# Block copies by halves on VectorE or ScalarE, with new engine orders, in a pseudo-inverse stage

## What was changed

The lists of all five engines are replaced by new ones. The steps `XTbd`, `Sbd`, `Sbd1`, `T3bd` and `ZTbd` give way to half steps (`XTbd0`, `XTbd1`, `Sbd0`, ... `ZTbd1`), each with its own waits and its own increment, and each stands in DVE's list or in ACT's. The new lists hold 165 halves on DVE (XTbd 6, Sbd 58, T3bd 54, ZTbd 47) and 123 on ACT (XTbd 10, Sbd 38, T3bd 42, ZTbd 33). By group: items 0 to 3 have 76 on DVE and 68 on ACT, items 4 to 7 have 89 on DVE and 55 on ACT. DVE's list grows from 528 to 597 steps and ACT's from 408 to 435; PE's 288, POOL's 24 and SP's 26 stay, in another order. The items of the first group now stand in the order 0, 1, 2, 3 (before: 0, 2, 1, 3), those of the second in the order 4, 5, 6, 7 (before: 4 and 6 first). The arithmetic of each step stays the same.

```diff
-        dve_steps = listed("""st0.0 st1.0 st3.0 st2.0 mv.0 st0.2 st1.2 pw.0 st3.2 st2.2 mv.2 st0.1 stl.0 pw.2 mvl.0 st1.1 xl.0
...
+        dve_steps = listed("""st1.0 st2.0 st3.0 st0.0 mv.0 st1.1 st2.1 pw.0 st3.1 st0.1 stl.0 mv.1 mvl.0 xl.0 pw.1 st1.2 st2.2
...
+            ZTlo.0.0 Zlo.0.0 ZTbd0.1.0 sum.3 gcol.2 rcp.3 st2.6 Slo.1.0 T2lo.0.1 Sbd1.1.0 X.3 rs.3 Z0lo.2
+            ZT0lo.2 T3lo.0.1 ZTbd0.0.2 T3bd1.0.1 T3bd0.0.1 st2.4 T2lo.1.0 XTlo.3 Zlo.0.1 ZTlo.0.1 cs.3 Slo.0.2
...
+        COPIES = {"XTbd": (XT_bd, ST_d), "Sbd": (ST_bd, ST_d), "T3bd": (ST_bd, ST_d), "ZTbd": (ZT_bd, ZT_d)}
+
+        def half(name, n):
+
+            dst, src = COPIES[name[:-1]]
+            j = int(name[-1])
+            r = slice(j * HALF, (j + 1) * HALF)
+            return dst[n % GR][r, :, :, j * M:(j + 1) * M], src[n % GR][r, :, :, :]
+
+        def source_low(name, *key):
+
+            if name[:-1] == "ZTbd":
+                return of(dve_steps, "ZTlo", key[0] - 1, key[1]) if key[0] else of(dve_steps, "ZT0lo", key[1])
+            return of(dve_steps, {"XTbd": "XTlo", "Sbd": "Slo", "T3bd": "T3lo"}[name[:-1]], *key)
+
+        def copied(eng, name, *key):
+
+            for j in "01":
+                k = (name + j, *key)
+                if k in place[id(act_steps)]:
+                    eng.wait_ge(p_act, of(act_steps, *k))
+                elif k in place[id(pool_steps)]:
+                    eng.wait_ge(p_pool, of(pool_steps, *k))
+                else:
+                    eng.wait_ge(p_dve, of(dve_steps, *k))
...
-            def blocks(dst, src, halves=range(2)):
-
+            def copy_half(name, *key):
                 act.wait_ge(p_zero, 3 * GR)
-                for j in halves:
-                    r = slice(j * HALF, (j + 1) * HALF)
-                    ins = sc.activation(dst[r, :, :, j * M:(j + 1) * M], src[r, :, :, :], ACT.Copy)
-                ins.then_inc(p_act, 1)
...
+                act.wait_ge(p_dve, source_low(name, *key))
+                to, src = half(name, key[-1])
+                sc.activation(to, src, ACT.Copy).then_inc(p_act, 1)
...
             def step_ZThi(it, n):
-                act.wait_ge(p_act, of(act_steps, "ZTbd", it, n))
+                copied(act, "ZTbd", it, n)
                 high("ZT", it, n, ZT_d, pb[n % GR][0], 0.25 / SS)
...
-            def blocks(lo_key, dst, src, halves=range(2)):
-
+            def copy_half(name, *key):
                 dve.wait_ge(p_zero, 3 * GR)
-                done(*lo_key)
...
+                dve.wait_ge(p_dve, source_low(name, *key))
+                to, src = half(name, key[-1])
+                v.tensor_copy(to, src).then_inc(p_dve, 1)
...
             def step_Z(it, n):
                 s = n % GR
-                pe.wait_ge(p_dve, of(dve_steps, "T3bd", it, n))
-                pe.wait_ge(p_act, of(act_steps, "ZTbd", it, n))
+                copied(pe, "T3bd", it, n)
+                copied(pe, "ZTbd", it, n)
                 product(pb[s][1], ZT_bd[s], ST_d[s]).then_inc(p_pe, 1)
 
             def step_ZT(it, n):
                 s = n % GR
-                pe.wait_ge(p_dve, of(dve_steps, "T3bd", it, n))
+                copied(pe, "T3bd", it, n)
                 product(pb[s][0], ST_bd[s], ZT_d[s]).then_inc(p_pe, 1)
```

More of the change, by code:

```diff
@@ new lines, in sandwich @@
+        pe_steps = listed("""pool.0 lT.0 pool.1 qk.0 logits.0 lT.1 qk.1 pool.2 logits.1 flip.0 lT.2 qk.2 sums.0 flip.1 g.0
+            logits.2 pool.3 sums.1 S.0.0 lT.3 g.1 T2.0.0 qk.3 flip.2 T3.0.0 S.0.1 logits.3 sums.2 Z.0.0 ZT.0.0
+            g.2 T2.0.1 S.1.0 T3.0.1 T2.1.0 flip.3 S.0.2 Z.0.1 ZT.0.1 T3.1.0 S.1.1 sums.3 Z.1.0 ZT.1.0 T2.0.2
+            T2.1.1 g.3 S.2.0 T3.0.2 T3.1.1 T2.2.0 S.0.3 Z.0.2 ZT.0.2 T3.2.0 Z.1.1 ZT.1.1 S.1.2 T2.0.3 Z.2.0
+            ZT.2.0 S.2.1 T3.0.3 T2.1.2 S.3.0 T3.1.2 T2.2.1 T2.3.0 Z.0.3 ZT.0.3 T3.2.1 T3.3.0 Z.1.2 ZT.1.2 S.1.3
+            Z.3.0 ZT.3.0 Z.2.1 ZT.2.1 S.2.2 T2.1.3 S.4.0 S.3.1 T3.1.3 T2.2.2 T2.4.0 T2.3.1 T3.2.2 T3.4.0 Z.1.3
+            ZT.1.3 T3.3.1 Z.2.2 Z.4.0 ZT.4.0 ZT.2.2 S.2.3 Z.3.1 ZT.3.1 S.5.0 S.3.2 S.4.1 T2.2.3 T2.5.0 T2.3.2
+            T3.2.3 T2.4.1 T3.5.0 T3.3.2 Z.2.3 T3.4.1 ZT.2.3 ZT.5.0 Z.4.1 pool.4 S.3.3 Z.3.2 ZT.4.1 ZT.3.2 lT.4
+            S.5.1 T2.3.3 S.4.2 qk.4 T2.5.1 T3.3.3 T2.4.2 logits.4 T3.5.1 T3.4.2 Z.3.3 ZT.3.3 ZT.5.1 S.4.3 Z.4.2
+            ZT.4.2 pool.5 S.5.2 T2.4.3 lT.5 T2.5.2 T3.4.3 flip.4 T3.5.2 qk.5 Z.4.3 ZT.4.3 sums.4 ZT.5.2 S.5.3
+            pool.6 logits.5 T2.5.3 lT.6 g.4 T3.5.3 qk.6 flip.5 S.0.4 ZT.5.3 logits.6 sums.5 pool.7 g.5 lT.7
+            T2.0.4 qk.7 flip.6 T3.0.4 S.0.5 sums.6 logits.7 T2.0.5 g.6 Z.0.4 ZT.0.4 flip.7 T3.0.5 S.1.4 sums.7
+            S.0.6 g.7 Z.0.5 ZT.0.5 T2.0.6 T2.1.4 S.0.7 S.1.5 T3.0.6 T3.1.4 T2.0.7 T2.1.5 Z.0.6 ZT.0.6 T3.0.7
+            T3.1.5 S.1.6 Z.1.4 ZT.1.4 Z.0.7 ZT.0.7 S.2.4 T2.1.6 S.1.7 Z.1.5 T2.2.4 ZT.1.5 T3.1.6 T2.1.7 T3.2.4
+            S.2.5 Z.1.6 T3.1.7 ZT.1.6 T2.2.5 Z.2.4 S.2.6 Z.1.7 ZT.1.7 T3.2.5 ZT.2.4 S.2.7 T2.2.6 S.3.4 Z.2.5
+            ZT.2.5 T2.2.7 T3.2.6 S.3.5 T2.3.4 T3.2.7 Z.2.6 ZT.2.6 T3.3.4 T2.3.5 S.3.6 Z.2.7 ZT.2.7 T3.3.5 Z.3.4
+            ZT.3.4 S.3.7 T2.3.6 S.4.4 Z.3.5 ZT.3.5 T2.3.7 T3.3.6 S.4.5 T2.4.4 T3.3.7 Z.3.6 ZT.3.6 T2.4.5 T3.4.4
+            Z.3.7 ZT.3.7 T3.4.5 S.4.6 Z.4.4 ZT.4.4 S.4.7 T2.4.6 Z.4.5 S.5.4 T2.4.7 T3.4.6 ZT.4.5 T3.4.7 T2.5.4
+            S.5.5 Z.4.6 ZT.4.6 Z.4.7 ZT.4.7 T3.5.4 S.5.6 S.5.7 T2.5.5 ZT.5.4 T3.5.5 T2.5.7 T2.5.6 T3.5.7 ZT.5.5
+            T3.5.6 ZT.5.7 ZT.5.6""")
@@ L255, in sandwich @@
+        pool_steps = listed("""qbd.0 qbd.1 qbd.2 gXT.0 gX.0 gXT.1 gX.1 qbd.3 gXT.2 gX.2 gXT.3 gX.3 qbd.4 qbd.5 gXT.4 gX.4 qbd.6
+            gXT.5 gX.5 qbd.7 gXT.6 gX.6 gXT.7 gX.7""")
+        sp_steps = listed("""x.0 x.1 x.2 x.3 lmout.0 x.4 x.5 x.6 lmout.1 lmout.2 lmout.3 ztout.0 x.7 ztout.1 lmout.4 ztout.2
+            lmout.5 lmout.6 ztout.3 lmout.7 early.0 early.1 ztout.4 ztout.5 ztout.7 ztout.6""")
         place = {id(steps): {k: n + 1 for n, k in enumerate(steps)} for steps in (pe_steps, act_steps, dve_steps, pool_steps)}
@@ L841, in step_Shi @@
                 high("S", it, n, ST_d, pb[n % GR][0], SS / (XS * ZS))
-            def step_Sbd1(it, n):
-                act.wait_ge(p_dve, of(dve_steps, "Slo", it, n))
-                blocks(ST_bd[n % GR], ST_d[n % GR], [1])
-            def step_ZTbd(it, n):
-                act.wait_ge(p_dve, of(dve_steps, "ZTlo", it - 1, n) if it else of(dve_steps, "ZT0lo", n))
-                blocks(ZT_bd[n % GR], ZT_d[n % GR])
             def step_T2hi(it, n):
@@ L860, in step_ZThi @@
             def step_ZThi(it, n):
[L861 removed]
+                copied(act, "ZTbd", it, n)
                 high("ZT", it, n, ZT_d, pb[n % GR][0], 0.25 / SS)
             step = {"ln": step_ln, "rstd": step_rstd, "xlT": step_xlT, "ql": step_ql, "kl": step_kl, "lm": step_lm,
[L865 to L866 removed]
+                    "exp": step_exp, "XT": step_XT, "XThi": step_XThi, "Z0hi": step_Z0hi, "ZT0hi": step_ZT0hi,
+                    "Shi": step_Shi, "T2hi": step_T2hi, "T3hi": step_T3hi, "Zhi": step_Zhi,
                     "ZThi": step_ZThi}
             for key in act_steps:
[L869 removed]
+                if key[0][:-1] in COPIES:
+                    copy_half(*key)
+                else:
+                    step[key[0]](*key[1:])
             act.wait_ge(p_pool, len(pool_steps))
@@ L1116, in low @@
                                        op0=ALU.mult, op1=ALU.subtract).then_inc(p_dve, 1)
-            def blocks(lo_key, dst, src, halves=range(2)):
+            def copy_half(name, *key):
                 dve.wait_ge(p_zero, 3 * GR)
-                done(*lo_key)
-                for j in halves:
-                    r = slice(j * HALF, (j + 1) * HALF)
-                    ins = v.tensor_copy(dst[r, :, :, j * M:(j + 1) * M], src[r, :, :, :])
-                ins.then_inc(p_dve, 1)
+                dve.wait_ge(p_dve, source_low(name, *key))
+                to, src = half(name, key[-1])
+                v.tensor_copy(to, src).then_inc(p_dve, 1)
             def step_cs(n):
@@ L1165, in step_Slo @@
                 low(("Shi", it, n), ST_d[n % GR], pm(pb[n % GR][0]), SS / (XS * ZS))
-            def step_Sbd(it, n):
-                blocks(("Slo", it, n), ST_bd[n % GR], ST_d[n % GR], [0])
             def step_T2lo(it, n):
@@ L1174, in step_T3lo @@
                 low(("T3hi", it, n), ST_d[n % GR], pm(pb[n % GR][0]), 1.0 / SS)
-            def step_T3bd(it, n):
-                blocks(("T3lo", it, n), ST_bd[n % GR], ST_d[n % GR])
             def step_Zlo(it, n):
```

157 lines of the change are left out of this document (88 added, 69 removed).

## What the kernel has to compute

```
s2 = softmax(einsum('bhmd,bhnd->bhmn', q_l, k_l))      # 8 items, 16 heads, 64 x 64
z = swapaxes(s2) / (col * row)
for _ in range(6):
    xz = s2 @ z
    z = 0.25 * z @ (13 I - xz @ (15 I - xz @ (7 I - xz)))
```

## Where the time went without the edit

| what | value |
|---|---|
| time, median of 3 runs | 1852.48 us (1850.31 to 1857.23) |
| the profiled execution's own time | 1859.59 us |
| its span, first to last instruction | 1857.9 us |
| mean granted TensorE clock | 0.945 |
| busy over the whole span | PE 85%, DVE 74%, ACT 56%, POOL 15% |

### One profiled run, no edit

One profiled execution on the slowest core, in us unless ns is written; L12 is line 12 of the kernel. 1 busy time (PEld: TensorE's weight loads), 2 busy tenths in 40 slices (PEclk: granted clock), 3 DMA queues, 4 the chain that ended last, 5 costly groups with the idle time before them and its releaser, 6 DMA issues. The chain is left out here.

```text
span 1857.9 us, 50685 instructions
## 1 busy us (share of the span) xinstructions
...
## 2 busy tenths in 40 slices
...
DMA packets 125844, 104.66 MB, mean 56 GB/s; under 512 B 30513, under 2 KB 123569, under 8 KB 125617
## 3 DMA queue, kind: packets, MB, share of 16 engines
...
## 5 line engine op out<-in xcount | busy, mean ns | idle before, releaser
L938 ACT ACTIVATE p<-wide 128x1024 f32<-128x1024 f32 x128 | 124.0, 1021 | 123.0 <-PE wide L1717 122.3
L1265 DVE TENSOR_REDUCE m<-wide 128x16 f16<-128x1024 f32 x128 | 150.6, 1218 | 39.9 <-PE wide L1601 39.6
L1777 PE MATMUL bank<-wrT,xrT 128*128 128x256 f32 x512 | 139.5, 433 | 43.8 <-ACT vv L904 35.9
L915 ACT ACTIVATE e<-wide 128x1024 f32<-128x1024 f32 x128 | 124.5, 1021 | 79.6 <-PE wide L1634 68.3
L1257 DVE TENSOR_REDUCE m<-wide 128x2 f32<-128x1024 f32 x128 | 150.0, 1215 | 2.9 <-PE wide L1581 2.9
L1777 PEld LDWEIGHTS bank<-wrT,xrT 128*128 128x128 f32 x512 | 109.4, 219 | 68.9 <-issue 39.8
L753 POOL TENSOR_TENSOR ob<-ob,xm 128x1024 f32<-128x1024 f32 x32 | 77.0, 2406 | 480.6 <-DVE ob L361 480.6
L1757 PE MATMUL bank<-wo,oT 128*128 128x256 f32 x512 | 120.9, 390 | 6.2 <-DVE xT L1225 3.6
L747 POOL TENSOR_TENSOR xkT<-x2T 128x1024 f32<-128x1024 f32 x32 | 60.7, 1897 | 430.5 <-ACT x2T L963 430.5
L1787 PE MATMUL acc<-xkT,wkT 128*128 128x512 f32 x256 | 118.8, 608 | 7.1 <-DVE xkT L1338 7.1
L737 POOL TENSOR_TENSOR xm<-yy,xres 128x1024 f32<-128x1024 f32 x32 | 78.2, 2443 | 307.0 <-DVE yy L361 163.9
...
## 6 DMA issues: line engine op xcount, KB each, us to landing
...
k_stack<-kh SPq DMA_DIRECT2D x256, 64.0 KB, 2.0
...
k_stack<-kl SPq DMA_DIRECT2D x128, 64.0 KB, 2.0
...
```

Source lines behind the costliest of these rows:

```text
L915: sc.activation(e3[w][:, :], wide[w][:, :], ACT.Exp).then_inc(wide_drained[w], 1)
L938: sc.activation(p1[:, 2 * j:2 * j + 2, :], wide[w][:, :].rearrange("p (a n) -> p a n", a=2), ACT.Exp).then_inc(wide_drained[w], 1)
L1265: v.tensor_reduce(m1[:, tiles, 2 * w:2 * w + 2, :].rearrange("p t q x -> p q t x"), wide[w][:, :].rearrange("p (q t x m) -> p q t x m", q= ...
L1777: ins = mm(bank[j][:, t * A:(t + 1) * A], xrT[:, k, tok], wrT[:, k, :], start=(k == 0), stop=(k == KB - 1))
```

## On the chip

Change in run time: -0.84%.

The changed kernel takes 1843.92 us (median of 7 runs, 1836.88 to 1851.76), the kernel before, measured with it, 1857.23 us (7 runs): a ratio of 0.9916, 95% interval 0.9889 to 0.9942, or 15.6 us less (the two medians differ by 13.3). In a later set of runs the ratio was 0.9884 (0.9838 to 0.9931), 1831.58 against 1853.51 us, or 21.5 us less. The forecast of 18 us lies between the two. As a time, 1843.92 us is 10 us above the forecast's 1834 and just past the 1822 to 1843 us of its likeliest case; about 5 of the 10 are that the kernel before, too, now took 1857.2 and not 1852.5 us.

What follows compares the result with a forecast made beforehand. ACT, filled by block copies, was taken to bound about 140 of part one's 415 us. Terms of -14 - 3 - 3 + 2 = -18 us took the median 1852.5 us to 1834 us, range 1812 to 1853 us.

Steps and rivals of the forecast that it cites:

- its likeliest case: Whole kernel: ACT's queue was last and the moved halves relieve it, 1822 to 1843 us; chance 55%.
- The bound: Part one: ACT, filled by block copies, bounds about 140 of 415 us; without it PE, DVE and ACT stand nearly level.
- Items 4 to 7, -14: 264 to 415 us: ACT loses 17 halves, PE's 123.2 us at 90% busy make 136.9 us, 14 us less.
- Items 0 to 3, passes, -3: Mainly 139 to 186 us: four fewer halves on ACT in passes 1 to 3, 3 us gained, bounds 0 to 8.
- Items 0 to 3, order, -3: DVE's list before item 3's passes: 10.6 us less work ahead, taken as 3 us gained, bounds 9 gained, 6 lost.
- Waits, +2: Additional waits and increments of the half steps on DVE, ACT and PE: 2 us lost, bounds 0 and 6.
- The sum: Whole kernel: -14 - 3 - 3 + 2 = -18 us, from the median 1852.5 to 1834 us.
- Terms at nothing: ZT halves on DVE, T3 halves on ACT and DMAs of x in part one: each costed at 0 us.
- Queues on both engines: Rival: each product needs the later of two queues, T3 halves on ACT come late; +15 us, 1867 us; chance 11%.
- the next bound stands close behind: Rival: three level engines at 84% give items 4 to 7 only 4 us; about -2, 1850 us; chance 16%.
- GpSimd's lock: Rival: POOL's steps in part one hold up DVE copies, 18 us, taking the whole gain; 1852 us; chance 3%.
- The signs named: Profile after: ACT 118 us, DVE 121, no ACT stretch above 93%, DVE's waits halved, part one's end near 397 us.

Runs made afterwards that it cites:

- the half steps alone: Lists of the kernel before with each block copy only split into half steps, same engines and places; ratio 1.0013 (0.9984 to 1.0041) against the kernel before.
- the two mixed kernels: Old order with the new division of halves, and new order with the old division; ratios 1.0114 and 1.0187 against the kernel before.

## Review

### Why the prediction was right, point by point

**The bound.** That ACT was the bound of the middle of items 4 to 7, and that DVE, PE and ACT come to stand level without it, is what the trace shows: 87% DVE, 88% PE, 84% ACT from 248 to 393 us.

**Items 4 to 7, -14 (bounds -4 to -23): measured -5.1.** This term was mis-sized. I had divided PE's 123.2 us by 90%. PE was busy 127.1 us, for nearly the same matmuls, 3668 against 3658, and only 88% of the time. At 90% the 127.1 us make 141.2 us, so about 4 us of the missing 9 are slower matmuls and about 4 the lower share. The slower matmuls go with the clock, 0.92 against 0.97. In the table of stretches of the changed kernel, then for one stretch of the kernel before:

```profile
232.00:248.00 16.00, 14.53 (x272) 12.53 (x269) 14.94 (x28) 8.89 (x17) 6.85 (x6) 1.00 0.11 36
248.00:264.00 16.00, 13.94 (x194) 12.52 (x195) 12.23 (x25) 9.26 (x15) 4.71 (x4) 0.68 0.15 48
...
248.00:296.00 48.00, 39.34 (x792) 36.93 (x793) 39.10 (x81) 34.22 (x51) 8.98 (x8) 0.75 0.10 32
```

```profile
248.00:296.00 48.00, 36.41 (x883) 32.27 (x878) 40.53 (x87) 42.70 (x61) 10.11 (x9) 0.96 0.11 35
```

In the 48 us after the end of item 3 the granted clock was a mix of its two levels (1.2 and 2.4 GHz), 0.75 of full speed on average, against 0.96 at the same times before. In the second execution of the changed kernel it was 0.86 there, and items 4 to 7 took 142.1 us in place of 145.7.

**Items 0 to 3, passes, -3 (0 to -8): measured -8.3**, just past the bound. In 139 to 186 us ACT stayed full, as I had not expected, but 1348 matmuls were done in place of 1259, at a clock of 1.00 against 0.96. That the four halves taken off ACT brought this is not shown: with no half moved, the old division's new lists end item 3 at 248.7 and 237.2 us, where the change ends it at 247.8.

**Items 0 to 3, order, -3 (-9 to +6): measured -8.4** at item 3's first `S`. I had worked out 10.6 us of DVE steps taken from ahead of item 3 and then cut this to 3, since what is put behind is still to be done before the group ends. The group ended 16.7 us earlier all the same. This is the step that failed: the cut from 10.6 to 3 rested on an argument and on no row. The value lies inside its bounds, but the bounds were for one effect at item 3; the old division with new lists shows that an order alone can give 19 to 24 us of part one.

**Waits, +2 (0 to +6): nothing measurable**, by the half steps alone, whose interval takes in the 2.

**The sum.** -18 came out because one term was too large by 9 us and two too small by 5 each. That is luck: I had put 14 of the 18 us into items 4 to 7, and 16.7 of the 21.8 us came in items 0 to 3. Deeper than that lies a fault of form: I added a gain of the division to a gain of the order. Each alone costs 17 or 25 us. At a fixed way of planning, the moved halves are worth 5 us of part one, or 9 to 10 of the median; new lists alone bring 9 to 14 us of the median. The sum also priced only the 21 halves that ACT loses on balance, while 155 change sides, 88 to DVE and 67 to ACT. The worth of the moved halves and of new lists together fits the change's 15.6 to 21.5 us, but the two come from other lists than its own, so they are no proof of its shares.

**Terms at nothing.** The `ZT` halves on DVE and the `T3` halves on ACT delayed no one by much: PE's waits for ACT's `ST_bd` from 46 to 380 us fell from 21.5 to 12.6 us. DVE's statistics waited as long for x as before, 7.4 us.

**The rivals.** Queues on both engines (+15): the old order with the new division ended part one 17 us later, with waits in both directions. A loss of that size and kind exists, and a fitting order avoids it; that the `T3` halves carry it, as I had it, was not tested. That the next bound stands close behind came nearer than the forecast for items 4 to 7, 5.1 us where this rival had 4; part of that was the clock, as above, and its nothing for items 0 to 3 came to 16.7 us. GpSimd's lock: a half on DVE took 0.436 us on average against 0.426, 1.7 us for 165 halves, where the rival had 18 us. The rule of the Trainium skill's "SBUF — State Buffer", section "Who interferes with whom", that a DVE copy which uses both ports and a GpSimd instruction exclude each other, agrees with the copy below, 1.26 us where others took 0.44, and the whole effect stays small. One copy that was held, and POOL's steps beside it (timelines of DVE and POOL):

```profile
243.28 1.26 DVE L1148 COPY ST_bd<-ST_d 64x1024 f16<-64x1024 f16 x1
```

```profile
242.86 2.58 POOL L728 TENSOR_TENSOR qbd<-qlT,head_mask 128x512 f32<-128x512 f32 x2 [1.93 <-ACT qlT L829]
```

**The signs named.** ACT's 118 us came to 122.0 and DVE's 121 to 126.5. No ACT stretch above 93%: wrong, 94% from 139 to 186 us. Waits of DVE for ACT to half: 2.7 of 17.8 us. Item 7's step of 16 or 17 us: 18.0 on average over its six `S` (288.4 to 378.4 us), against 19.7 before (304.3 to 402.6); the 18.3 us of the earlier trace rows was one of its shorter steps. Part one's end near 397 us: 393.5.

**What stays open.** Which pairs of steps make the misfit of the two mixed kernels was not traced. The old division with new lists gains 24 and 19 us of part one in its profiles and only 14 and 9 in the medians. Most of that is the choice of execution: the two that were profiled took 1836.56 and 1833.17 us, 6 and 11 us below their medians, and part two, the same code in every kernel, took from 1435 to 1453 us in the profiled executions. So the differences of a few us of part one are less sure than the medians.
